# One-column activations that choose where ScalarE loads its function tables, in an eight-layer kernel

## The chip, the cores and the metric

The kernel runs on the 8 NeuronCores of one Trainium2 chip. Each core computes 4 of the 32 batch entries and exchanges nothing with the others. The metric is the device time of one execution in microseconds, that of the slowest core; lower is better.

## The reference

Eight sublayers stand one behind the other on `x` (32 x 64 x 128), each behind a layer norm and with a residual:

```python
x = x + L0_xattn(layernorm(x), ctx)      # 16-head attention
x = x + L0_ffn(layernorm(x))             # low-rank feed-forward, gelu
x = x + L1_xattn(layernorm(x), ctx)      # LSTM over the 64 steps, attention over ctx in each
x = x + L1_ffn(layernorm(x))             # 8 experts (top 1) and a shared one, silu
x = x + L2_xattn(layernorm(x), ctx, ctx) # mLSTM: log-sigmoid gates, exp, a norm for each head
x = x + L2_ffn(layernorm(x))             # quantised linear, depthwise conv, silu, linear
x = x + L3_xattn(ctx, ctx, layernorm(x)) # attention on sampled keys and values, 5 per head
x = x + L3_ffn(layernorm(x))             # 8 experts (top 2) and a shared one, silu

def _layernorm(x, axis=-1, eps=1e-05):
    m = jnp.mean(x, axis=axis, keepdims=True)
    v = jnp.var(x, axis=axis, keepdims=True)
    return (x - m) / jnp.sqrt(v + eps)
```

## The kernel before

A core holds its 4 x 64 tokens with the 128 features on the partitions (`x`, 128 x 256). Every engine has its own instruction stream, written out by generators that yield a place in time and are merged in that order; semaphores tie the streams together. An engine runs its own stream strictly in order.

**The order of the work.** Attention and feed-forward of layer 0 are computed for the first 16 time steps, then the recurrence of layer 1 begins: 64 steps (`l_step_tensor`, `l_step_vector`, `l_step_scalar`; ScalarE's part lies on lines 878 to 885). Beside its steps run the rest of layer 0 and the later layers for a first piece of the sequence (c = 0, 33 steps). Behind the last step `side_by_side` lays two works beside each other on each engine: the sampled attention of the first piece (`d7_scalar`, `d7_vector`, `d7_tensor`), and the later layers of the second piece (c = 1, 31 steps: norm4, experts, norm5, mLSTM, head norm, norm6, conv feed-forward, norm7). Then follow the sampled attention of the second piece and, behind a last norm over all 256 columns, the second expert layer (`last_scalar`).

**The norm.** `ln_tensor` multiplies by the centring matrix (L160), ScalarE squares the result (`ln_scalar`, L172), TensorE averages the squares over the partitions (L164), ScalarE takes the root (L174), and VectorE the reciprocal and the product (`ln_vector`, L177 and L182):

```python
nc.scalar.activation(ln_q[:, 0:cols], ps[:, LNB, 0:cols], ACT.Square).wait_op(ln_centred, n + 1, GE).then_inc(ln_squared, 1)
yield h + 1
nc.scalar.activation(ln_r[:, 0:cols], ps[:, LNB, 256:256 + cols], ACT.Sqrt, bias=eps[:, :]).wait_op(ln_var, n + 1, GE).then_inc(ln_std, 1)
```

Nine norms take this form: one over all tokens at the start, two of layer 0, five of the second piece (norm4, norm5, the head norm, norm6, norm7) and the last. The other norms take their root on GpSimd (`lnc_*`) and use nothing of ScalarE but a square and a copy. In norm7 and the last norm (`alone=True`) TensorE runs multiplications on a constant tile (L811) around the two of the norm.

**The tables.** ScalarE evaluates a function from a table that has to be loaded. No load is written in the kernel: the compiler puts one (ACT_TABLE_LOAD, under the line of the activation it serves) directly in front of the first activation that the table in place lacks. A load waits for no semaphore, the activation behind it does. `d7_scalar` has already one activation that serves nothing else (L1960, `d7_first`, an Exp of the one-column tile `eps_ln`).

**Behind norm5** comes `l5_scalar`, which writes the gates' Abs (L1565), Exp (L1566) and Ln (L1568); VectorE adds the gates before it (L1513), takes the result (L1522), and TensorE sums it over time (L1477). **Behind norm6** comes `b6_scalar`: a turned copy (L1727) that TensorE multiplies (L1668). Between these stand rows of the first piece's sampled attention: TensorE spreads positions (L1870), ScalarE takes Abs (L1976), VectorE turns it into a weight (L1939), and TensorE samples with it (L1855). After the fifth of a half VectorE computes the scores (L1916 to L1921), and ScalarE copies the values (L1966) and takes Exp (L1969).

Of the kernel before, what the change touches and what calls it, by code (L numbers as in the profile page):

```python
# [12 lines left out]
ACT = mybir.ActivationFunctionType  # L13
# [65 lines left out]
def build(nc, w, mask, out):  # L79
    ctx = ExitStack()  # L80
    with ctx:
        def sb(name, shape, dt=F32):
            return ctx.enter_context(nc.sbuf_tensor(name, shape, dt))
# [7 lines left out]
        for pack, parts in PACKS.items():  # L91
            tiles[pack] = sb("pack_" + pack, [128, sum(c for _, _, c in parts)])
            loaded[pack] = sem("loaded_" + pack)
            at = 0
# [15 lines left out]
        eps_ln, eps_head = sb("eps_ln", [128, 1]), sb("eps_head", [128, 1])  # L110
# [41 lines left out]
        def ln_index(c, which):  # L152
            if (c, which) == (0, 4):
                return 12
            if (c, which) == (1, 0):
                return 11
            return 7 + 5 * c + which
# [9 lines left out]
                pe.wait_ge(ln_std, n + 1)  # L167
                l_fill(5)

        def ln_scalar(act, h, n, cols, eps):  # L170
            yield h
            nc.scalar.activation(ln_q[:, 0:cols], ps[:, LNB, 0:cols], ACT.Square).wait_op(ln_centred, n + 1, GE).then_inc(ln_squared, 1)  # L172
            yield h + 1
            nc.scalar.activation(ln_r[:, 0:cols], ps[:, LNB, 256:256 + cols], ACT.Sqrt, bias=eps[:, :]).wait_op(ln_var, n + 1, GE).then_inc(ln_std, 1)  # L174
# [1811 lines left out]
        def width(c, second):  # L1986
            r0, r1 = (RANGE_B if second else RANGE_A)[c]
            return r0, r1, B * (r1 - r0)
# [129 lines left out]
        def later_scalar(act, c):  # L2118
            _, _, na = width(c, False)
            u = UNITS[c]  # L2120

            def norm(stage, which, cols, eps):
                if c == 0:
                    return lnc_scalar(act, u[stage], ln_index(c, which), cols)
                return ln_scalar(act, u[stage]["at"], ln_index(c, which), cols, eps)

            yield from norm("norm4", 0, na, eps_ln)
            if c == 0:
                yield from ms_scalar(act, u["mix4"])
            else:  # L2130
                yield from mx_scalar(act, u["mix4"]["at"], c)
            yield from norm("norm5", 1, na, eps_ln)
            yield from l5_scalar(act, u["lstm5"], c)
            yield from norm("heads5", 2, na, eps_head)
            yield from norm("norm6", 3, na, eps_ln)
            yield from b6_scalar(act, u["ffn6"], c)
            yield from norm("norm7", 4, NB, eps_ln)

# [331 lines left out]
```

## Time and profile before

| | |
|---|---|
| time of the kernel, median of 3 runs | 502.69 us (501.71 to 504.16) |
| the profiled execution: time, span of its slowest core | 502.26 us, 500.7 us (core 2) |
| spans of its 8 cores | 495.5 to 500.7 us |
| granted TensorE clock of the cores, mean | 0.826 to 0.862, core 2 0.830 |
| busy: TensorE matmul, VectorE, ScalarE, GpSimd | 389.4 (78%), 276.6 (55%), 165.4 (33%), 57.5 us (11%) |
| chain that ended last: TensorE, VectorE, ScalarE, issue | 46%, 27%, 16%, 9% |

The profiled execution is one run, taken on its slowest core. A granted clock of 1.00 is 2.4 GHz, one of 0.50 is 1.2 GHz. In the chain, each piece of time is put down to the work that the next one waited for; "issue" is time in which nothing that the profile shows was waited for.

### The profile page before, as it was taken

How to read it: one execution, taken by the hardware profiler on the slowest of the kernel's cores; microseconds unless marked ns; L12 is line 12 of the kernel's file. 1: busy time of each engine (PE TensorE's matmuls, PEld its weight loads, DVE VectorE, ACT ScalarE, POOL GpSimd, SP SyncE). 2: the span in 40 equal slices, each digit the busy share in tenths (PEclk: the TensorE clock that was granted, in tenths of full speed). 3: DMA queues.
4: the chain of work that ended last, by engine and by line, in shares of the span. 5: the costliest groups of instructions: out<-in, count | busy, mean ns of one | idle time of the engine just before them, and what ended most of it. 6: DMA issues, size and time to landing. Idle time of an engine off the chain costs nothing.

```text
span 500.7 us, 18271 instructions; the slowest of 8 cores (495.5 to 500.7 us)
## 1 busy us (share of the span) xinstructions
PE 389.4 (78%) x7780; PEld 261.7 (52%) x7780; DVE 276.6 (55%) x1066; ACT 165.4 (33%) x587; POOL 57.5 (11%) x183
## 2 busy tenths in 40 slices
PE   3476988787788888789989988886797865674797
PEld 2464455544545444566656544443686643452475
DVE  1321555656575566657755565665264456355754
ACT  2026253322434332323332233343215234352211
POOL 1540013322110001340012002000100000000000
PEclk9695599977899997979996679996578555977999
DMA  8200243342320000000000000000000000000000
GB/s 223 72 4 1 83 113 91 100 109 72 105 79 3 3 3 2 3 3 3 3 4 1 3 3 3 1 3 2 2 0 3 0 3 0 1 3 0 2 0 12
DMA packets 3825, 14.04 MB, mean 28 GB/s; under 512 B 544, under 2 KB 672, under 8 KB 3488
## 3 DMA queue, kind: packets, MB, share of 16 engines
q1 hardware_dynamic: 3744, 12.87, 9.1%
q8 instruction: 62, 1.02, 0.8%
q14 instruction: 19, 0.16, 0.1%
HBM read 12.73 MB, written 0.13 MB: 26 GB/s over the span
## 4 chain that ended last, share of the span: by engine, by line
PE 46%; DVE 27%; ACT 16%; issue 9%; DMA 2%; POOL 1%; POOLq 0%; SPq 0%; DVEq 0%
PE ps L817 5%; PE ps L811 4%; PE ps L828 4%; ACT l_p L882 4%; PE ps L848 4%; DVE l_uv L862 3%; DVE l_pt L871 3%; ACT l_tt L878 3%; PE ps L293 2%; DVE l_ct L864 2%; ACT l_tc L880 2%; DVE l_nmax L869 2%; DVE l_tt L863 2%; DVE l_hm L867 2%; DMA pack_attn<-in_attn 2%
## 5 line engine op out<-in xcount | busy, mean ns | idle before, releaser
L811 PE MATMUL ps<-l_fill 128*128 128x384 bf16 x222 | 55.9, 369 | 1.2 <-ACT ln_r L174 0.8
L828 PE MATMUL ps<-l_cq,l_hm 128*4 128x64 f32 x512 | 20.2, 234 | 24.2 <-DVE l_hm L867 24.0
L882 ACT ACTIVATE l_p<-ps,l_nmax 128x65 f32<-128x65 f32 x64 | 20.3, 317 | 53.4 <-DVE l_nmax L869 53.2
L862 DVE SCALAR_TENSOR_TENSOR l_uv<-l_tt 128x64 f32<-128x64 f32 x64 | 16.4, 256 | 35.8 <-ACT l_tt L878 35.7
L878 ACT ACTIVATE l_tt<-ps 128x96 f32<-128x96 f32 x64 | 16.1, 251 | 46.9 <-PE ps L817 46.2
L885 ACT ACTIVATE l_y<-ps,l_rcp 128x32 f32<-128x32 f32 x64 | 18.4, 288 | 39.6 <-PE ps L848 38.0
L817 PE MATMUL ps<-pack_lstm,l_attn 128*4 128x128 f32 x504 | 28.0, 298 | 2.8 <-DVE l_attn L874 1.4
L803 PE MATMUL ps<-pack_lstm,xn 128*4 128x128 f32 x512 | 29.2, 306 | 1.2 <-DVE xn L182 1.2
L811 PEld LDWEIGHTS ps<-l_fill 128*128 128x128 bf16 x222 | 20.0, 107 | 19.1 <-issue 11.0
L833 PE MATMUL ps<-pack_lstm,l_hm 128*32 128x128 f32 x512 | 29.2, 301 | 0.0
L870 DVE TENSOR_TENSOR l_ch<-l_cw,ps 128x256 f32<-128x256 f32 x64 | 27.0, 422 | 2.9 <-PE ps L833 2.8
L880 ACT ACTIVATE l_tc<-l_ct 128x4 f32<-128x4 f32 x64 | 13.2, 206 | 46.4 <-DVE l_ct L864 46.4
L838 PE MATMUL ps<-pack_lstm,l_hm 128*4 128x128 f32 x504 | 28.4, 299 | 0.0
L869 DVE TENSOR_REDUCE l_nmax<-ps 128x1 f32<-128x65 f32 x64 | 14.4, 225 | 23.5 <-PE ps L828 22.9
L874 DVE STREAM_TRANSPOSE l_attn<-l_y 128x32 f32<-128x32 f32 x64 | 13.5, 212 | 22.0 <-ACT l_y L885 21.4
L828 PEld LDWEIGHTS ps<-l_cq,l_hm 128*4 128x4 f32 x512 | 7.0, 84 | 34.1 <-DVE l_hm L867 33.2
L177 DVE RECIPROCAL ln_r<-ln_r 128x124 f32<-128x124 f32 (+3 forms) x9 | 9.3, 1031 | 28.1 <-ACT ln_r L174 28.1
L234 POOL TENSOR_SCALAR lnc_y<-lnc_v 64x2 int32<-64x2 int32 (+3 forms) x9 | 1.7, 187 | 199.5 <-DVE lnc_v L223 199.5
L848 PE MATMUL ps<-l_ch,l_pt 128*4 128x32 f32 x1024 | 20.2, 199 | 4.9 <-DVE l_pt L871 0.3
L841 PE MATMUL ps<-l_sum,pack_lstm 128*4 128x1 f32 x512 | 13.6, 165 | 12.2 <-ACT l_p L882 12.0
L841 PEld LDWEIGHTS ps<-l_sum,pack_lstm 128*4 128x4 f32 x512 | 7.2, 85 | 28.9 <-ACT l_p L882 26.8
L1976 ACT ACTIVATE shared<-ps,pack_mid 128x512 f32<-128x512 f32 x20 | 13.4, 686 | 13.5 <-PE ps L1870 13.3
(397 smaller groups left out, 867.0 us busy)
## 6 DMA issues: line engine op xcount, KB each, us to landing
pack_moe<-in_moe SPq DMA_DIRECT2D x16, 433.0 KB, 3.6
pack_lstm<-in_lstm SPq DMA_DIRECT2D x1, 1634.5 KB, 14.3
pack_attn<-in_attn SPq DMA_DIRECT2D x1, 1048.5 KB, 8.9
pack_mid<-in_mid SPq DMA_DIRECT2D x2, 485.5 KB, 3.5
pack_mid<-in_mid SPq DMA_DIRECT2D x2, 485.0 KB, 3.6
pack_first<-in_first SPq DMA_DIRECT2D x1, 448.0 KB, 4.0
pack_ffn<-in_ffn SPq DMA_DIRECT2D x1, 402.5 KB, 10.1
out_x<-pack_first SPq DMA_DIRECT2D x1, 128.0 KB, 1.9
```

What stands on the lines that cost most here:

```text
L803: nc.tensor.matmul(g[32 * j:32 * j + B], xn[:, t:TOK:T], w_x[:, j, :], start=True, stop=False)
L811: nc.tensor.matmul(ps[:, SC, 128:128 + FILL], l_fill16[:, 0:128], l_fill16[:, 0:FILL], start=True, stop=True)
L817: mm = nc.tensor.matmul(g[32 * j:32 * j + B], l_attn[:, t - 1, 0:B], w_a[:, j, :], start=False, stop=True)
L828: mm = nc.tensor.matmul(score[32 * j:32 * j + B, 0:T], l_hm[:, cut(j, B)], l_cq[:, cut(j, T)], start=False, stop=True)
L833: mm = nc.tensor.matmul(hpart[t % 2][32 * b:32 * b + 32], l_h[:, b:b + 1].broadcast_to([128, 32]), v["wout_h"], start=True, stop=True)
L838: nc.tensor.matmul(g[32 * j:32 * j + B], l_h, w_h[:, j, :], start=False, stop=False)
L848: mm = nc.tensor.matmul(ctxt[t % 2][32 * j:32 * j + B], l_pt[:, 32 * k:32 * k + B], l_ch[:, k, cut(j, 32)], start=k == 0, stop=k == 1)
L862: nc.vector.scalar_tensor_tensor(l_uv[:, :, :], l_tt[:, 0:2, :], 1.0, l_tt[:, 2:5:2, :], ALU.add, ALU.mult).wait_op(l_tanh_ready, t + 1, G ...
L869: nc.vector.tensor_reduce(l_nmax[:, :], score, AX.X, ALU.max, negate=True).wait_op(l_scored, t + 1, GE).then_inc(l_max_ready, 1)
L870: nc.vector.tensor_tensor(l_ch[:, :, :], l_cw[:, :, :], spread(hpart[t % 2], 1, 2), ALU.add).wait_op(l_hp_ready, t + 1, GE).then_inc(l_ch_ ...
L878: nc.scalar.activation(l_tt[:, 0:3, :].rearrange("p a b -> p (a b)"), gates_of(t)[:, 0:96], ACT.Tanh, scale=0.5).wait_op(l_gates_ready, t ...
L882: nc.scalar.activation(l_p[:, :], score, ACT.Exp, bias=l_nmax[:, :], accum_out=l_sum[:, :]).wait_op(l_max_ready, t + 1, GE).then_inc(l_exp ...
```

## The change

A helper `table(function)` writes an activation of one column: it reads the constant tile `eps_ln` and writes a column of a new tile `table_of` that nothing reads, with no semaphore. `ln_scalar` calls it with Sqrt in front of the square of a norm, unless `early` is set. For the second piece's norms 0, 1 and 3 (norm4, norm5, norm6) `early` is set: norm4's Sqrt call stands at the start of `later_scalar`, norm5's directly behind the experts, and norm6 has none, since it follows the head norm. A call with Exp stands behind norm5 and behind norm6 of the second piece. That is ten more activations on ScalarE (8 Sqrt, 2 Exp); nothing else is added, removed or moved.

```diff
@@ -167,8 +167,17 @@
                 pe.wait_ge(ln_std, n + 1)
                 l_fill(5)
 
-        def ln_scalar(act, h, n, cols, eps):
+        table_of = sb("table_of", [128, 16])
+        tables = itertools.count()
+
+        def table(function):
+            at = next(tables)
+            nc.scalar.activation(table_of[:, at:at + 1], eps_ln[:, :], function)
+
+        def ln_scalar(act, h, n, cols, eps, early=False):
             yield h
+            if not early:
+                table(ACT.Sqrt)
             nc.scalar.activation(ln_q[:, 0:cols], ps[:, LNB, 0:cols], ACT.Square).wait_op(ln_centred, n + 1, GE).then_inc(ln_squared, 1)
             yield h + 1
             nc.scalar.activation(ln_r[:, 0:cols], ps[:, LNB, 256:256 + cols], ACT.Sqrt, bias=eps[:, :]).wait_op(ln_var, n + 1, GE).then_inc(ln_std, 1)
@@ -2122,17 +2131,24 @@
             def norm(stage, which, cols, eps):
                 if c == 0:
                     return lnc_scalar(act, u[stage], ln_index(c, which), cols)
-                return ln_scalar(act, u[stage]["at"], ln_index(c, which), cols, eps)
-
+                return ln_scalar(act, u[stage]["at"], ln_index(c, which), cols, eps, early=which in (0, 1, 3))
+
+            if c == 1:
+                table(ACT.Sqrt)
             yield from norm("norm4", 0, na, eps_ln)
             if c == 0:
                 yield from ms_scalar(act, u["mix4"])
             else:
                 yield from mx_scalar(act, u["mix4"]["at"], c)
+                table(ACT.Sqrt)
             yield from norm("norm5", 1, na, eps_ln)
+            if c == 1:
+                table(ACT.Exp)
             yield from l5_scalar(act, u["lstm5"], c)
             yield from norm("heads5", 2, na, eps_head)
             yield from norm("norm6", 3, na, eps_ln)
+            if c == 1:
+                table(ACT.Exp)
             yield from b6_scalar(act, u["ffn6"], c)
             yield from norm("norm7", 4, NB, eps_ln)
 
```

Two places of ScalarE's order. Lines of the changed kernel are 9 higher than those of the kernel before in all that follows `table`: L1985 is L1976, L181 and L183 are L172 and L174. First ScalarE from the last experts of norm5's stage to the gates' Exp, before:

```order
L1057 ACTIVATE mx_th<-ps 128x248 x2
L1976 ACTIVATE shared<-ps,pack_mid 128x512 x2
L172 ACTIVATE ln_q<-ps 128x124
L174 ACTIVATE ln_r<-ps,eps_ln 128x124
L1976 ACTIVATE shared<-ps,pack_mid 128x512
L1565 ACTIVATE l_fa<-l_gate 128x8
L1566 ACTIVATE l_fa<-l_fa 128x8
```

The same place in the changed kernel (L175 is the added activation):

```order
L1066 ACTIVATE mx_th<-ps 128x248 x2
L175 ACTIVATE table_of<-eps_ln 128x1
L1985 ACTIVATE shared<-ps,pack_mid 128x512 x2
L181 ACTIVATE ln_q<-ps 128x124
L183 ACTIVATE ln_r<-ps,eps_ln 128x124
L175 ACTIVATE table_of<-eps_ln 128x1
L1985 ACTIVATE shared<-ps,pack_mid 128x512
L1574 ACTIVATE l_fa<-l_gate 128x8
L1575 ACTIVATE l_fa<-l_fa 128x8
```

The Sqrt call stands ahead of two Abs of the sampled attention, and the Exp call ahead of the third, of the gates' Abs and of the gates' Exp. Second, ScalarE from norm6 to the turned copy of the conv feed-forward, before:

```order
L172 ACTIVATE ln_q<-ps 128x124
L174 ACTIVATE ln_r<-ps,eps_ln 128x124
L1976 ACTIVATE shared<-ps,pack_mid 128x512
L1966 COPY shared<-ps 128x320
L1969 ACTIVATE d_sc<-d_sc 128x40
L1727 COPY b_xqt<-ps 128x124
```

and now:

```order
L181 ACTIVATE ln_q<-ps 128x124
L183 ACTIVATE ln_r<-ps,eps_ln 128x124
L175 ACTIVATE table_of<-eps_ln 128x1
L1985 ACTIVATE shared<-ps,pack_mid 128x512
L1975 COPY shared<-ps 128x320
L1978 ACTIVATE d_sc<-d_sc 128x40
L1736 COPY b_xqt<-ps 128x124
```

Here the Exp call stands ahead of an Abs and a copy of the sampled attention, where before the Exp of `d_sc` was the first that needed another table than the root.

## Rows read from the trace of the kernel before

The core is core 2, the slowest.

**Rows 1.** Groups of ScalarE by line: busy us, mean ns | idle before

```profile
L174 ACT ACT_TABLE_LOAD x7 | 9.0, 1283 | 0.1
```

**Rows 2.** Timeline, norm of the first feed-forward: start us, us, instruction [idle before <-releaser]

```profile
37.77 1.28 ACT L174 ACT_TABLE_LOAD   x1
...
37.81 0.69 PE L164 MATMUL ps<-ln_q,pack_first 128*128 128x64 f32 x2 [0.31 <-ACT ln_q L172]
39.07 0.31 ACT L174 ACTIVATE ln_r<-ps,eps_ln 128x64 f32<-128x64 f32 x1
```

**Rows 3.** Timeline around norm4 of the second piece

```profile
344.93 0.27 ACT L172 ACTIVATE ln_q<-ps 128x124 f32<-128x124 f32 x1 [1.90 <-PE ps L160]
...
347.15 1.28 ACT L174 ACT_TABLE_LOAD   x1
...
347.28 2.05 PE L1697 MATMUL ps<-b_hqt,pack_mid 128*128 128x128 f32 x8 [0.35 <-ACT b_hqt L1739]
...
350.20 0.29 DVE L1720 TENSOR_TENSOR pack_first<-ps,pack_first 128x128 f32<-128x128 f32 x1
```

**Rows 4.** Timeline around norm5 and the gates behind it

```profile
379.41 0.69 ACT L1976 ACTIVATE shared<-ps,pack_mid 128x512 f32<-128x512 f32 x1 [1.15 <-PE ps L1870]
...
380.13 0.43 DVE L1939 TENSOR_SCALAR shared<-shared 128x512 f32<-128x512 f32 x1 [0.91 <-ACT shared L1976]
...
381.94 0.48 PE L164 MATMUL ps<-ln_q,pack_first 128*128 128x124 f32 x2 [0.36 <-ACT ln_q L172]
...
383.20 0.36 ACT L174 ACTIVATE ln_r<-ps,eps_ln 128x124 f32<-128x124 f32 x1
383.46 0.68 ACT L1976 ACTIVATE shared<-ps,pack_mid 128x512 f32<-128x512 f32 x1
...
385.61 0.17 DVE L1513 TENSOR_TENSOR l_gate<-ps,l_gpre 128x16 f32<-128x16 f32 x1 [0.43 <-PE ps L1454]
...
386.05 1.28 ACT L1566 ACT_TABLE_LOAD   x1
...
388.05 0.60 PE L1477 MATMUL ps<-l_logf,pack_mid 128*128 128x8 f32 x2 [0.16 <-DVE l_logf L1522]
```

**Rows 5.** Timeline around the head norm, norm6 and the rows behind it

```profile
405.58 0.79 PE L164 MATMUL ps<-ln_q,pack_mid 128*128 128x124 f32 x2 [0.36 <-ACT ln_q L172]
...
406.84 0.36 ACT L174 ACTIVATE ln_r<-ps,eps_head 128x124 f32<-128x124 f32 x1
...
411.40 0.69 ACT L1976 ACTIVATE shared<-ps,pack_mid 128x512 f32<-128x512 f32 x1
...
413.41 0.42 DVE L1635 TENSOR_REDUCE b_amax<-ps 62x2 f32<-62x256 f32 x1 [0.46 <-PE ps L1656]
...
416.88 0.20 DVE L1921 TENSOR_TENSOR d_sc<-d_sc,d_mx 128x40 f32<-128x40 f32 x1
417.77 0.24 ACT L1969 ACTIVATE d_sc<-d_sc 128x40 f32<-128x40 f32 x1
```

**Rows 6.** Timeline around norm7

```profile
433.28 0.49 PE L164 MATMUL ps<-ln_q,pack_first 128*128 128x128 f32 x2 [0.20 <-ACT ln_q L172]
...
434.55 0.37 ACT L174 ACTIVATE ln_r<-ps,eps_ln 128x128 f32<-128x128 f32 x1
...
436.22 0.20 ACT L1960 ACTIVATE d_first<-eps_ln 128x1 f32<-128x1 f32 x1
```

**Rows 7.** Timeline around the last norm

```profile
461.60 1.22 PE L164 MATMUL ps<-ln_q,pack_first 128*128 128x256 f32 x2 [0.15 <-ACT ln_q L172]
...
462.86 0.47 ACT L174 ACTIVATE ln_r<-ps,eps_ln 128x256 f32<-128x256 f32 x1
```

**Rows 8.** Busy time by stretch: five engines, then granted clock, DMA share, GB/s

```profile
385.00:391.00 6.00, 5.84 (x89) 5.08 (x90) 2.14 (x9) 2.49 (x5) 0.00 (x0) 0.54 0.01 3
```

**Rows 9.** The same for line 878: ACT busy, clock; five recurrence steps each

```profile
266.70:292.00 25.30, 1.26 (x5) 0.57 0.01 2
296.20:317.80 21.60, 1.26 (x5) 1.00 0.01 3
```

## The prediction

> **What bounds the kernel now.** I read the chain of waits first. No engine is full: TensorE is busy for 78% of the span, and the chain passes through TensorE, VectorE and ScalarE in turn. So time is lost wherever the next engine of the chain waits, and a wait on ScalarE counts although ScalarE is busy for only 33%. Second, the groups by line: seven of the nine roots of line 174 have a table load directly ahead, of 1283 ns each [rows 1]. Seven times 1.28 us is 9.0 us, 1.8% of the span; the question is how much of that is really waited for. So third, the timeline around every load. A load waits for no semaphore: it starts as soon as the activation before it is done. Where ScalarE then has to wait anyway, the load is hidden. Between square and root it is hidden only in part, since TensorE's averaging (L164) runs at the same time.
>
> **How a norm gains.** In the last norm the averaging takes 1.22 us, ends at 462.82, and the root starts at 462.86, 0.04 us behind it [rows 7]. That is what a root does that isn't held up by its load. I put every other root 0.04 us behind the end of its averaging and take the difference to where it stands.
>
> - The two norms of the first feed-forward and behind it (one is shown, both measure the same): averaging ends at 38.50, the root could start at 38.54 and starts at 39.07 [rows 2]. 0.53 us each, **1.06 us** for both. They lie ahead of the recurrence with nothing beside them.
> - norm4: here the root waits for a copy that stands between square and root on ScalarE, and its load starts only behind that copy, at 347.15 [rows 3]. Without the load the root comes 1.30 us earlier. But what the chain takes next is L1720 on VectorE, behind the norm's product, and it needs the product L1697 of TensorE, which runs from 347.28 for 2.05 us, to 349.33 [rows 3]. L1720 moves from 350.20 to 349.37: **0.83 us**. What is late next is that product.
> - norm5: averaging ends at 382.42, so the root moves from 383.20 to 382.46, 0.74 us [rows 4].
> - head norm: averaging ends at 406.37, root from 406.84 to 406.41 [rows 5]: **0.43 us**.
> - norm7: averaging ends at 433.77, root from 434.55 to 433.81 [rows 6]: **0.74 us**.
> - norm6 has no load before and none now; the first norm has one that ends long before the data: both nothing. The last norm: **0**, since averaging at this clock is as long as the load [rows 7]. If it ran at the full clock it would be half as long, so the bounds are 0 and 0.61 us.
>
> **What the new activations cost.** Ten activations of one column. The nearest row is L1960, the same form on the same tile: 0.20 us [rows 6]. A moved load and its activation thus take 1.28 + 0.20 = 1.48 us of ScalarE. Ahead of norm4's square ScalarE sits idle for 1.90 us [rows 3], so they fit; the squares of the feed-forward, of the head norm, of norm7 and of the last norm have more. Cover gone, each would cost up to 1.48 us. Three calls do not stand in idle time that size:
>
> - *Sqrt ahead of norm5.* It stands ahead of two Abs of the sampled attention. ScalarE is idle for 1.15 us ahead of the first, which starts at 379.41 [rows 4]. So load and activation start at 378.26, and with some 0.05 us between instructions the Abs starts at 379.79, 0.38 us late. VectorE's L1939 waits for it [rows 4], TensorE samples behind that, and the norm's centring is queued behind the sampling. I let the whole 0.38 us through: norm5 gains 0.74 - 0.38 = 0.36 us.
> - *Exp behind norm5.* Before, the load for the gates' Exp starts at 386.05 and ends at 387.33 [rows 4], in the open. Now the root ends at 382.46 + 0.38 + 0.36 = 383.20 and load plus activation hold ScalarE until 384.71. The third Abs (0.68 us), which stood at 383.46, ends at 385.39; L1939 behind it (0.43 us) ends at 385.85. On VectorE the gates' sum L1513 is queued behind that: 385.87 where it stood at 385.61. The Exp could start 0.44 us later, as now its load does: 386.31, which is 1.02 us ahead of 387.33. But TensorE waits only 0.16 us ahead of L1477, the first product that needs it [rows 4]; until then TensorE is busy with the keys and with sampling. So at L1477 TensorE, shifted by 0.36, gains 0.16 more: **0.52 us** for norm5 and the gates together. Late next: TensorE's own stream. Bounds: 0 (the delays behind the Abs eat all) and 0.74 + 1.28 = 2.02 us. I take 0.52, since it follows row by row.
> - *Exp behind norm6.* Before, the Exp of `d_sc` is ready when L1921 ends, at 417.08, and starts at 417.77 behind its load; the turned copy that TensorE waits for is queued behind it [rows 5]. Without the load it is 0.66 us earlier. But now the Abs that stands at 411.40 comes 1.48 us later and ends at 413.57; L1939 behind it ends at 414.03, and L1635, at 413.41 now, is queued behind that on VectorE [rows 5]: 0.62 us late, with all of the quantisation that the chain runs through. Left: **0.04 us**, between -0.62 and +0.66.
>
> The Trainium skill (ScalarE: Activation LUTs, "What ACT_TABLE_LOAD costs") counts a drain of 1.38 us beside the load of 1.28 for a switch. The trace doesn't show it: the load of 37.77 ends at 39.05 and the root starts at 39.07 [rows 2]. By that rule the two Exp calls and norm5's Sqrt call would each hold the Abs behind them for 1.38 us more, an estimate from the page that brings the sum below to about nothing.
>
> **The sum.** 1.06 + 0.83 + 0.52 + 0.43 + 0.04 + 0.74 + 0 = 3.62 us. The lower bounds give 1.06 + 0.83 + 0 + 0.43 - 0.62 + 0.74 + 0 = 2.44, the upper ones 1.06 + 1.30 + 2.02 + 0.43 + 0.66 + 0.74 + 0.61 = 6.82. The profiled execution took 502.26 us, 0.43 below the median of 502.69; I take the sum off the median: **499.1 us**, with its own range of 498.0 to 500.3.
>
> **The rivals.**
>
> 1. *The order costs nothing.* The Abs rows have slack that I don't see, and the gates' load counts in full: 502.7 - 6.8 = 495.9 us. Against it: VectorE's and TensorE's queues behind each Abs are strict, and 0.16 us of waiting at L1477 cannot give 1.28. Chance 0.10.
> 2. *TensorE's clock holds behind norm5.* The granted clock is 0.54 between 385 and 391 with TensorE busy for 5.84 of 6 us [rows 8]; it falls behind the wait for norm5, and that wait gets shorter. If that stretch ran at the full clock, its 5.84 us would be 2.9: 496.2 us. Against it: most of the wait stays (reciprocal and product of VectorE). Chance 0.10.
> 3. *The clock is lost in the recurrence: slower than before.* Five steps at a mean clock of 0.57 take 25.30 us, five at 1.00 take 21.60 [rows 9], 0.74 us a step. The first two norms move the whole recurrence by 1.06 us against whatever decides the clock. If five more steps fall to the lower clock, the gain is gone; seven, as long as the stretch shown and half as much again, cost 5.2 us: 504.3 us. For it: the cores' spans lie 5.2 us apart with their clocks at 0.826 to 0.862. Against it: no wait of TensorE in a step gets longer. Chance 0.14.
> 4. *The change doesn't do what it says*: the activations are dropped, as nothing reads them, or the load stays where it was: 502.7 us. Against it: L1960's result isn't read either, and it is in the trace [rows 6]. Chance 0.04.
> 5. *A load holds ScalarE for longer than its record.* At twice 1.28 us the first Abs comes 1.28 later, L1477 0.78 later than in my sum (387.03 + 1.28 against 387.53), and L1635 1.28 later: 3.3 us, 502.4 us. The drain that the Trainium skill counts (ScalarE: Activation LUTs, "What ACT_TABLE_LOAD costs") would be such a hold. Against it: no root starts later than 0.02 us behind its load [rows 2]. Chance 0.03.
>
> **The numbers.** My forecast has 0.50, the rivals 0.10, 0.10, 0.14, 0.04 and 0.03; 0.09 is left for smaller losses of clock that land between 500.2 and 502.6. A difference of 0.5% (2.5 us) is about what can be told from none. Faster than 500.2: 0.46 of my case and rivals 1 and 2, 0.66. Slower than 505.2: half of rival 3, 0.07. Between: 0.27. The range goes from rival 1's 495.9 to 502.6; outside are rival 3, half of rival 4 and what may fall below rival 1.
>
> **What would show it.** Right: no load between any square and its root; roots 0.04 us behind the averaging; first and third Abs around norm5 some 0.4 and 1 us late against their neighbours; L1513 and L1635 directly behind L1939; L1477 without a wait; the recurrence starting 1.06 us earlier. Wrong: a load still on the root's line, a square waiting for a load, a gap of more than 0.1 us behind a load, or a recurrence that takes longer from its first step to its last than before.

## The result and the profile after

The changed kernel takes **497.46 us** (median of 4 runs, 495.24 to 499.41) against 502.2 us before (4 runs, 501.3 to 504.16): a ratio of 0.990, 95% interval 0.986 to 0.993. It is faster, by 1.0%. The forecast was 499.1 us with a range of 495.9 to 502.6: the sign is right, the time is in the range, and the gain came out larger, 4.7 us where the sum, taken off the 502.69 us then known, had 3.6. The profiled execution took 497.18 us; its slowest core is core 6, with a span of 495.6 us against 500.7 us for core 2 before. Line numbers below are those of the changed kernel: the root is L183 (before L174), the square L181, the reciprocal L186, and what stands behind `ln_scalar` is 9 higher (L1939 is L1948, L1477 is L1486, L1635 is L1644).

The groups of ScalarE by line show that the loads went where the change puts them:

```profile
L175 ACT ACT_TABLE_LOAD x10 | 12.8, 1283 | 1.5 <-DVE eps_head L2336 1.3
...
L175 ACT ACTIVATE table_of<-eps_ln 128x1 f32<-128x1 f32 x10 | 2.0, 203 | 0.1
```

Against [rows 1]: none of the seven loads is left on the root's line. Ten stand on the line of the new call, one for each call: the seven, the two of the Exp, and the first norm's, which was not in [rows 1] since it stands elsewhere. As many loads as before, of the same 1283 ns; each new activation takes 0.20 us, as L1960 did in [rows 6].

Now the stretches of [rows 2 to 7], on core 6. The columns are start us, us, instruction and, in brackets, the idle time before it and who ended it. The norm of the first feed-forward:

```profile
37.02 0.22 ACT L181 ACTIVATE ln_q<-ps 128x64 f32<-128x64 f32 x1 [1.60 <-PE ps L160]
...
37.30 0.43 PE L164 MATMUL ps<-ln_q,pack_first 128*128 128x64 f32 x2 [0.31 <-ACT ln_q L181]
...
37.77 0.31 ACT L183 ACTIVATE ln_r<-ps,eps_ln 128x64 f32<-128x64 f32 x1 [0.53 <-PE ps L164]
```

The root's releaser is now the averaging, 37.30 + 0.43 = 37.73, and it starts 0.04 us behind it, as the prediction had it. It is 0.75 us behind the square; before it was 1.54 us, on every core. The averaging takes 0.43 us here, for the clock falls only behind it. Before, too, it took 0.43 us on five of the eight cores, and 0.69 only on the three whose clock had fallen by then, core 2 of [rows 2] among them. Core 0 before:

```profile
37.11 0.43 PE L164 MATMUL ps<-ln_q,pack_first 128*128 128x64 f32 x2 [0.31 <-ACT ln_q L172]
```

Norm4 of the second piece:

```profile
343.51 0.27 ACT L181 ACTIVATE ln_q<-ps 128x124 f32<-128x124 f32 x1 [0.39 <-PE ps L160]
...
345.60 0.37 ACT L183 ACTIVATE ln_r<-ps,eps_ln 128x124 f32<-128x124 f32 x1
...
345.85 2.05 PE L1706 MATMUL ps<-b_hqt,pack_mid 128*128 128x128 f32 x8 [0.34 <-ACT b_hqt L1748]
...
346.97 0.29 DVE L191 TENSOR_TENSOR mx_xn<-ps,ln_r 128x124 f32<-128x124 f32 x1
...
347.94 0.29 DVE L1729 TENSOR_TENSOR pack_first<-ps,pack_first 128x128 f32<-128x128 f32 x1 [0.68 <-PE ps L1706]
```

L1729 is 4.43 us behind the square where L1720 was 350.20 - 344.93 = 5.27 us behind it [rows 3]. The norm's own product is ready at 347.26, and L1729 still waits 0.68 us for TensorE's L1706: this is the wait that was forecast as late next. Norm5 and the gates:

```profile
376.41 0.67 ACT L1985 ACTIVATE shared<-ps,pack_mid 128x512 f32<-128x512 f32 x1
377.65 0.69 ACT L1985 ACTIVATE shared<-ps,pack_mid 128x512 f32<-128x512 f32 x1 [0.56 <-PE ps L1879]
378.60 0.27 ACT L181 ACTIVATE ln_q<-ps 128x124 f32<-128x124 f32 x1 [0.27 <-PE ps L160]
...
379.45 0.36 ACT L183 ACTIVATE ln_r<-ps,eps_ln 128x124 f32<-128x124 f32 x1 [0.57 <-PE ps L164]
379.83 1.28 ACT L175 ACT_TABLE_LOAD   x1
...
381.12 0.20 ACT L175 ACTIVATE table_of<-eps_ln 128x1 f32<-128x1 f32 x1
381.23 0.67 ACT L1985 ACTIVATE shared<-ps,pack_mid 128x512 f32<-128x512 f32 x1
381.68 0.86 PE L1472 MATMUL ps<-l_xn,l_k 128*128 128x62 f32 x6
381.94 0.43 DVE L1948 TENSOR_SCALAR shared<-shared 128x512 f32<-128x512 f32 x1 [0.84 <-ACT shared L1985]
382.28 0.17 DVE L1522 TENSOR_TENSOR l_gate<-ps,l_gpre 128x16 f32<-128x16 f32 x1
382.38 0.39 PE L1879 MATMUL ps<-d_ixt,d_sel 120*128 120x128 bf16 x4
...
382.69 0.46 PE L1864 MATMUL ps<-d_kvb,shared 128*32 128x32 f32 x32
382.72 0.21 ACT L1575 ACTIVATE l_fa<-l_fa 128x8 f32<-128x8 f32 x1
...
383.42 0.39 PE L1486 MATMUL ps<-l_logf,pack_mid 128*128 128x8 f32 x2 [0.27 <-DVE l_logf L1531]
```

The queueing is as forecast: root, load, activation, third Abs, L1948, and the gates' sum L1522 directly behind it, with no idle time in front. But the gates' Exp (L1575) comes 4.12 us behind the square, where it was 387.33 - 381.62 = 5.71 us, and L1486 starts at 4.82 us where L1477 was at 388.05 - 381.62 = 6.43. That is 1.61 us, not the 0.90 of the forecast (0.74 of the norm and 0.16 of the wait). The windows below say why. They are the first three stretches of 2 us behind norm5's square: us, busy time of TensorE, its weight loads, VectorE, ScalarE and GpSimd, then TensorE's granted clock (1.00 is 2.4 GHz, 0.50 is 1.2 GHz), DMA share, GB/s. Before, from 381.62:

```profile
381.62:383.62 2.00, 1.10 (x38) 0.87 (x38) 0.21 (x2) 1.97 (x4) 0.00 (x0) 1.00 0.00 0
383.62:385.62 2.00, 0.63 (x6) 0.66 (x6) 1.54 (x4) 0.53 (x1) 0.00 (x0) 0.98 0.00 0
385.62:387.62 2.00, 2.00 (x38) 1.80 (x41) 0.17 (x1) 1.74 (x4) 0.00 (x0) 0.50 0.03 8
```

and after, from 378.60:

```profile
378.60:380.60 2.00, 1.10 (x38) 0.87 (x38) 0.95 (x2) 1.41 (x3) 0.00 (x0) 1.00 0.00 0
380.60:382.60 2.00, 1.36 (x14) 1.38 (x14) 0.97 (x4) 1.41 (x4) 0.00 (x0) 1.00 0.00 0
382.60:384.60 2.00, 1.46 (x58) 1.15 (x59) 0.74 (x4) 1.08 (x4) 0.00 (x0) 0.88 0.03 8
```

Before, TensorE was at the upper level until 3.9 us behind the square and at the lower from there on. After, the second stretch has 1.36 us of TensorE's work where it had 0.63 us, and the clock falls at 5.5 us. So the rows between norm and gates, which had stood at half clock (L1463 x6 at 1.44, L1870 at 0.63, L1855 at 0.66 us), now run at full clock (0.86, 0.39, 0.46 us in the rows above). Two things moved: these rows come 0.73 us earlier with the norm, and the fall comes 1.6 us later. The rows had been the cover of the gates' load. At full clock they cover less, and the load would be in the open. L1486 was forecast to start without a wait; it waits 0.27 us.

Behind norm6, the load in its new place, the Abs behind it and VectorE's rows behind that:

```profile
404.61 0.27 ACT L181 ACTIVATE ln_q<-ps 128x124 f32<-128x124 f32 x1 [1.86 <-PE ps L160]
...
406.15 1.28 ACT L175 ACT_TABLE_LOAD   x1
...
407.56 0.67 ACT L1985 ACTIVATE shared<-ps,pack_mid 128x512 f32<-128x512 f32 x1
...
408.26 0.43 DVE L1948 TENSOR_SCALAR shared<-shared 128x512 f32<-128x512 f32 x1 [0.84 <-ACT shared L1985]
408.60 0.41 DVE L1644 TENSOR_REDUCE b_amax<-ps 62x2 f32<-62x256 f32 x1
```

Norm7 and the last norm:

```profile
427.88 0.49 PE L164 MATMUL ps<-ln_q,pack_first 128*128 128x128 f32 x2 [0.20 <-ACT ln_q L181]
428.41 0.37 ACT L183 ACTIVATE ln_r<-ps,eps_ln 128x128 f32<-128x128 f32 x1 [0.58 <-PE ps L164]
...
454.97 1.22 PE L164 MATMUL ps<-ln_q,pack_first 128*128 128x256 f32 x2 [0.15 <-ACT ln_q L181]
456.23 0.47 ACT L183 ACTIVATE ln_r<-ps,eps_ln 128x256 f32<-128x256 f32 x1 [1.31 <-PE ps L164]
```

In both the root stands 0.04 us behind the end of its averaging. And the chain's intervals, which add up to the span. They run from the square of one norm to that of the next, since every norm has one. First the slowest core of each profile, then the mean over all eight cores (us):

| from square to square | core 2 before | core 6 after | mean before | mean after | forecast |
|---|---|---|---|---|---|
| start to first ff norm | 37.53 | 37.02 | 36.94 | 36.71 | 0 |
| the two ff norms | 8.64 | 7.74 | 8.64 | 7.84 | -0.53 |
| second ff norm, recurrence, up to norm4 | 298.76 | 298.75 | 296.61 | 296.26 | -0.53 |
| norm4 to norm7 of piece one | 6.51 | 5.66 | 6.51 | 5.68 | -0.83 |
| to norm5 | 30.18 | 29.43 | 30.03 | 29.35 | +0.38 |
| norm5 to head norm | 23.63 | 21.89 | 23.63 | 22.09 | -0.90 |
| head norm to norm6 | 4.56 | 4.12 | 4.56 | 4.12 | -0.43 |
| norm6 to norm7 | 23.14 | 22.94 | 23.32 | 22.87 | -0.04 |
| norm7 to last norm | 28.22 | 26.99 | 28.40 | 26.78 | -0.74 |
| last norm to end | 39.56 | 41.11 | 39.43 | 40.49 | 0 |
| span | 500.7 | 495.6 | 498.07 | 492.19 | -3.62 |

Every row but the recurrence's and the end's gains what was forecast or more, most of all the two around norm5. The recurrence's row hides the second norm's half microsecond in its own spread: its eight cores lie between 294.16 and 298.79 us before and between 293.55 and 298.75 after. The 0.23 us of the first row, in which nothing waited for a load, is scatter as well: the cores' starts lie between 35.9 and 38.1 us. One row loses, the end. In the end stretch the changed kernel falls to the lower clock for some 3 us on five of eight cores, as here on core 6:

```profile
466.50:468.50 2.00, 0.70 (x4) 0.24 (x4) 1.30 (x8) 0.00 (x0) 0.00 (x0) 1.00 0.00 0
468.50:470.50 2.00, 1.37 (x4) 0.96 (x5) 1.28 (x4) 0.00 (x0) 0.00 (x0) 0.74 0.00 0
470.50:472.50 2.00, 2.00 (x6) 1.62 (x5) 0.69 (x1) 0.00 (x0) 0.00 (x0) 0.50 0.00 0
```

On the three cores without it the stretch takes 39.4 us, as on every core before. That shorter waits cause this fall is not shown: run 1 below, in which no load moves, has 40.8 us or more there on four of its cores, and run 2 has 41.0 on two.

### The profile page after: what moved, and what is told of

Its sections match the earlier page's. It is cut to its first block, busy times and chain, and to the rows that moved or that the text cites. A ratio compares the mean times of both kernels' runs of the same rounds, so it can differ in the third digit from the quotient of the medians.

```text
span 495.6 us, 18281 instructions; the slowest of 8 cores (490.2 to 495.6 us)
## 1 busy us (share of the span) xinstructions
PE 388.4 (78%) x7780; PEld 259.9 (52%) x7780; DVE 276.3 (56%) x1066; ACT 167.0 (34%) x597; POOL 57.1 (12%) x183
## 3 DMA queue, kind: packets, MB, share of 16 engines
q8 instruction: 62, 1.02, 0.9%
## 4 chain that ended last, share of the span: by engine, by line
PE 47%; DVE 26%; ACT 15%; issue 9%; DMA 2%; POOL 1%; POOLq 0%; SPq 0%; DVEq 0%
PE ps L826 5%; PE ps L820 4%; PE ps L837 4%; PE ps L857 4%; ACT l_p L891 4%; DVE l_uv L871 3%; DVE l_pt L880 3%; ACT l_tt L887 3%; PE ps L302 2%; DVE l_ct L873 2%; ACT l_tc L889 2%; DVE l_nmax L878 2%; DVE l_tt L872 2%; DVE l_hm L876 2%; DMA pack_attn<-in_attn 2%
## 5 line engine op out<-in xcount | busy, mean ns | idle before, releaser
L820 PE MATMUL ps<-l_fill 128*128 128x384 bf16 x222 | 57.0, 376 | 0.4
L878 DVE TENSOR_REDUCE l_nmax<-ps 128x1 f32<-128x65 f32 x64 | 14.4, 226 | 23.8 <-PE ps L837 23.2
L883 DVE STREAM_TRANSPOSE l_attn<-l_y 128x32 f32<-128x32 f32 x64 | 13.5, 211 | 22.1 <-ACT l_y L894 21.6
L186 DVE RECIPROCAL ln_r<-ln_r 128x124 f32<-128x124 f32 (+3 forms) x9 | 9.3, 1031 | 23.5 <-ACT ln_r L183 23.5
L876 DVE SCALAR_TENSOR_TENSOR l_hm<-l_ot,l_tc 128x4 f32<-128x4 f32 x64 | 11.1, 173 | 11.4 <-ACT l_tc L889 11.4
## 6 DMA issues: line engine op xcount, KB each, us to landing
pack_lstm<-in_lstm SPq DMA_DIRECT2D x1, 1634.5 KB, 14.5
```

What stands on the lines that cost most here:

```text
L820: nc.tensor.matmul(ps[:, SC, 128:128 + FILL], l_fill16[:, 0:128], l_fill16[:, 0:FILL], start=True, stop=True)
L878: nc.vector.tensor_reduce(l_nmax[:, :], score, AX.X, ALU.max, negate=True).wait_op(l_scored, t + 1, GE).then_inc(l_max_ready, 1)
```

## The experiments

My theory after the profile: the chain gains what the loads had held up, and the clock adds to it or takes from it where shorter waits move its falls. Its rivals in words: the added activations act by themselves; the clock behind norm5 needs the shift that the first two norms give; the gates' load never counted, and the clock alone gave what norm5 gained over the forecast. Every ratio is against the kernel before.

**1. The calls without the loads.**

```diff
-            nc.scalar.activation(table_of[:, at:at + 1], eps_ln[:, :], function)
+            nc.scalar.activation(table_of[:, at:at + 1], eps_ln[:, :], ACT.Square)
```

> All ten added activations stay, each as a Square, which needs no table of its own, so no load moves. Theory Q (a moved load gains only what the engine next in line waited for; added rows in idle time cost nothing): nine loads stay between square and root or ahead of the Exps, time within 0.3% of the kernel before (about 502), square to square 8.64 us in the feed-forward, norm4 to its follower 6.5, norm5 to head norm 23.6. Rival A (ten more instructions cost something by themselves): 10 x 0.2 = 2 us slower, 504. Rival C (the gain comes from the timing of the clock, not from the loads): part of the 5 us gain shows here too.

Measured: 502.3 us against 502.37, ratio 0.9996 (0.998 to 1.001). The ten activations are in the trace, at a mean of 0.199 us; seven loads are back on the root's line, and the intervals up to the last norm are those of before (norm5 to head norm 23.79 against 23.63, norm7 to last 28.20 against 28.40 in the mean). The end is not: it takes 40.8 to 45.2 us on four cores, 39.4 on the others. The activations themselves cost nothing that the time shows (their 2 us in a row would be 0.4%), and the difference comes from where the loads stand. The first rival falls.

**2. The first three norms alone**, and **3. all but those.**

```diff
-            if not early:
+            if not early and n < 3:
```

together with the four calls of the second piece taken out; and in the other kernel

```diff
-            if not early:
+            if not early and n >= 3:
```

> Only the Sqrt calls of the first three norms stay. Theory Q: square to square in the feed-forward falls from 8.64 to 7.85 us as in the full change, the start of the recurrence comes some 1.1 to 1.3 us earlier, and norm4 to follower stays 6.5, norm5 to head norm 23.6, head norm to norm6 4.56, norm7 to last norm 28.5: time about 501.1. Rival C: moving the whole recurrence against the clock changes intervals that hold no edit, so those behind norm5 or norm7 move by 1 us or more though nothing in them is edited.

> The calls of the first three norms are left out, all others stay. Theory Q: feed-forward back at 8.64 us, norm4 to follower 5.67, norm5 to head norm 21.9 to 22.8, head norm to norm6 4.13, norm6 to norm7 22.9 as in the full change; time 498 to 499.5. If the gain of 1.7 us between norm5 and head norm and of 1.6 us between norm7 and the last norm needs the shift by the first norms (rival C), they fall to 0.9 and 0.74 here.

Measured: 500.5 us, ratio 0.997 (0.995 to 0.999), and 498.31 us, 0.993 (0.991 to 0.995). The two gains, 0.3% and 0.7%, add up to the 1.0% of the change. With the ff norms alone their interval is 7.87 us in the mean as in the change, and the rest is near that of before (norm5 to head norm 23.79, norm7 to last norm 28.08 against 28.40). With the second piece alone, norm5 to head norm takes 21.9 to 22.05 us on five cores and 23.15 on three, norm7 to last norm 27.4. So the gain around norm5 needs no shift from the first norms: the second rival falls.

**4. Without the two Exp calls.** The lines `if c == 1:` / `table(ACT.Exp)` in front of `l5_scalar` and `b6_scalar` are taken out.

```diff
             yield from norm("norm5", 1, na, eps_ln)
-            if c == 1:
-                table(ACT.Exp)
             yield from l5_scalar(act, u["lstm5"], c)
```

> Both Exp calls are left out, all Sqrt calls stay. Theory Q: norm5 to head norm loses no more than 0.2 to 0.3 us (the gates' sum isn't held back, but its Exp waits for its load again), so 22.1 instead of 21.9; norm6 to norm7 goes from 22.94 back to 23.19; time at most 0.5 us above the full change. Rival P (a load in the open counts in full, the order costs nothing): 1.28 us more between norm5 and head norm and 0.66 between norm6 and norm7, 1.9 us above the full change.

Measured: 498.29 us, ratio 0.993 (0.991 to 0.995). This run decides about norm5, for its cores differ in where the clock fell. On core 0 it fell 5.5 us behind the square at 371.33, as in the change:

```profile
374.60 0.17 DVE L1522 TENSOR_TENSOR l_gate<-ps,l_gpre 128x16 f32<-128x16 f32 x1 [0.43 <-PE ps L1463]
...
375.03 1.28 ACT L1575 ACT_TABLE_LOAD   x1
...
377.03 0.59 PE L1486 MATMUL ps<-l_logf,pack_mid 128*128 128x8 f32 x2 [1.14 <-DVE l_logf L1531]
```

and on core 1 already 2.4 us behind the square at 382.09:

```profile
385.77 0.17 DVE L1522 TENSOR_TENSOR l_gate<-ps,l_gpre 128x16 f32<-128x16 f32 x1 [0.84 <-PE ps L1463]
...
386.20 1.28 ACT L1575 ACT_TABLE_LOAD   x1
...
388.20 0.60 PE L1486 MATMUL ps<-l_logf,pack_mid 128*128 128x8 f32 x2
```

With the gates' rows at half clock no wait of L1486 is shown (0.09 us lie ahead of it): TensorE's own rows cover the load. With them at full clock TensorE waits 1.14 us. The two intervals to the head norm are 22.90 and 23.32 us; in the change they are 21.90 where the clock fell at 5.5 us and 23.15 where it fell at 2.4 us (core 5). So the Exp call is worth **1.00 us with the gates' rows at full clock and 0.17 us with them at half clock**. The forecast's 0.16 fits the second case, but that takes a fall earlier than the kernel before had. On core 3 the clock fell at 4.1 us behind the square at 377.76, about where it fell before, and yet:

```profile
380.85 0.86 PE L1472 MATMUL ps<-l_xn,l_k 128*128 128x62 f32 x6
...
383.47 0.59 PE L1486 MATMUL ps<-l_logf,pack_mid 128*128 128x8 f32 x2 [0.95 <-DVE l_logf L1531]
```

L1472 starts 3.09 us behind the square, where L1463 started 385.43 - 381.62 = 3.81 us behind it on core 2 before, and so it still runs at full clock: the norm's own 0.74 us carries the rows in front of a fall that has not moved. The interval here is 22.91 us; with the call and a fall at 3.9 to 4.0 us it is 22.05 on two cores of run 3 and 22.21 on one of run 6, so the call is worth 0.7 to 0.86 us there. The third rival falls too: with the clock's fall at one and the same place the call makes 0.7 to 1.0 us of difference, and with the late fall but no call the interval is only 0.73 us shorter than before's 23.63, about what the root's 0.74 gives by itself.

My expectation missed here: it let the two calls be worth at most 0.5 us of the whole time, and the ratios differ by some 1.8 us, nearer to rival P's 1.9, though their intervals overlap.

Behind norm6, the turned copy (L1736) that TensorE waits for comes 8.09 us behind the square without the call, 7.82 with it, on every core: the call gains 0.27 us, not 0.04. Norm6 to norm7 doesn't show it in this run (22.82 to 22.87 us on the cores with the fall at 5.5 us, against 22.94 in the change); TensorE has 1.0 us less at the lower level there.

**5. The Exp calls one place later**, behind the Abs instead of in front of it; the two calls of the change are taken out.

```diff
             yield u["abs"]
+            if c == 1:
+                table(ACT.Exp)
             nc.scalar.activation(fa, f, ACT.Abs).wait_op(l5_gcopied, c + 1, GE).then_inc(l5_abs, 1)
...
             yield h + d7_chunk(NK, 1)
+            if c == 0:
+                table(ACT.Exp)
             copy_values(1)
```

> All ten calls stay, but each Exp call stands one place later: behind norm5 between the sampled attention's Abs and the gates' Abs (ScalarE idle there for 1.68 us), behind norm6 between the Abs and the copy of the values (idle 3.9 us). Theory Q (the calls cost what they hold back: 0.4 us at the gates' sum and 0.4 us at the maximum behind norm6): norm5 to head norm 21.9 -> 21.5, norm6 to norm7 22.94 -> 22.2 to 22.5, time about 0.8 to 1.1 us below the full change. Rival P (the order costs nothing): both intervals stay at 21.9 and 22.9, same time as the full change.

Measured: 496.29 us, ratio 0.989 (0.986 to 0.991), no different from the change. Locally it does all that the rows promise: the gates' Exp comes 3.71 us behind the square (4.12 in the change), the interval to the head norm is 21.6 us on six cores, and the turned copy behind norm6 comes at 7.43 us, the full 0.66 us below 8.09. But norm6 to norm7 takes 23.45 us on five cores (22.94 in the change), and norm7 to the last norm 28.6 us: of these 52 us, TensorE has 34.9 us at the lower clock where in the change it has 22 to 26. My expectation, 0.8 to 1.1 us less time, missed: the clock takes back what the order gave.

**6. The gates' Exp call without the one behind norm6.**

```diff
             yield from norm("norm6", 3, na, eps_ln)
-            if c == 1:
-                table(ACT.Exp)
             yield from b6_scalar(act, u["ffn6"], c)
```

> The Exp call behind norm6 is left out, the one behind norm5 stays. Theory Q: norm5 to head norm as in the full change (21.9 or 22.05), norm6 to norm7 22.8 as without both calls, so the call behind norm6 is worth -0.2 to +0.1 us and the one behind norm5 1.0 to 1.2. Rival P: norm6 to norm7 0.66 us longer than with the call, 23.6.

Measured: 496.16 us, ratio 0.989 (0.986 to 0.992). The turned copy is back at 8.09 us; cores with 21.9 us behind norm5 have 23.2 us from norm6 to norm7 instead of 22.94, the 0.27. It doesn't show in the total: the call behind norm6 is below what the measurement can tell. I had expected 22.8 us, and rival P 23.6; the 23.2 lies between.

**7. Norm5's Sqrt call at the square** instead of ahead of the two Abs, where it is taken out.

```diff
-                return ln_scalar(act, u[stage]["at"], ln_index(c, which), cols, eps, early=which in (0, 1, 3))
+                return ln_scalar(act, u[stage]["at"], ln_index(c, which), cols, eps, early=which in (0, 3))
```

> norm5's Sqrt call stands directly ahead of its square, behind the two Abs, where ScalarE was idle for only 0.26 us. Theory Q: the square comes 1.2 us late, so norm7's square of the first piece to norm5's square is 30.4 to 30.7 instead of 29.4, and 0.26 us of the Abs' delay is given back; norm5 to head norm at most 0.5 us shorter or unchanged; time 0.7 to 1.2 us above the full change. Rival P: where the call stands is the same, since the load is off the root: no difference.

Measured: 499.17 us, ratio 0.995 (0.993 to 0.997), half of the gain lost. The load now stands between the last Abs and the square, which is 30.5 us behind the norm7 before it instead of 29.4: 1.1 of the 1.48 us are in the open. What was not expected: the clock then falls 1.4 us behind the square on six cores, and the interval to the head norm is 23.14 us instead of 21.90. TensorE had stood idle for the load just before (core 0, square at 373.67):

```profile
372.00:374.00 2.00, 0.49 (x10) 0.31 (x3) 0.43 (x1) 1.90 (x4) 0.00 (x0) 1.00 0.00 0
374.00:376.00 2.00, 1.08 (x38) 0.86 (x38) 1.06 (x2) 1.48 (x2) 0.00 (x0) 0.76 0.00 0
```

The run also prices the call's place in the change. With it ahead of the two Abs, the first of them is 27.24 us behind the norm7 before it; without it 27.15 us, with a clock that rises 0.33 us later, worth half of that. That makes the call's delay 0.09 + 0.16 = 0.25 us, an estimate, where 0.38 was forecast.

**8. Three loads behind norm6.**

```diff
             if c == 1:
                 table(ACT.Exp)
+                table(ACT.Sqrt)
+                table(ACT.Exp)
             yield from b6_scalar(act, u["ffn6"], c)
```

> Behind norm6 stand Exp, Sqrt and Exp calls instead of one Exp: two more loads and activations, 2.97 us more of ScalarE ahead of the Abs. Theory Q: the Abs starts at 5.9 instead of 2.95 us behind norm6's square, VectorE's maximum L1644 behind it 2.97 us later (3.99 -> 6.95), and norm6 to norm7 grows from 22.9 to 25.8 or 25.9. Rival P (the Abs has slack, as it belongs to the sampled attention): growth under 1 us.

Measured: 500.02 us, ratio 0.997 (0.995 to 0.999), 3.8 us worse than the change at its ratio. Core 0:

```profile
404.08 1.28 ACT L175 ACT_TABLE_LOAD   x1
405.37 0.20 ACT L175 ACTIVATE table_of<-eps_ln 128x1 f32<-128x1 f32 x1
405.58 1.28 ACT L175 ACT_TABLE_LOAD   x1
...
408.49 0.67 ACT L1985 ACTIVATE shared<-ps,pack_mid 128x512 f32<-128x512 f32 x1
```

One load with its activation takes 405.58 - 404.08 = 1.50 us, two more take 3.00, and the turned copy comes 10.83 instead of 7.82 us behind the square: 3.01. So this place is on the path for all that is put there. Norm6 to norm7 takes 25.5 to 26.0 us on four cores, near the 25.8 to 25.9 expected, and 27.1 on the other four, where TensorE has some 4 us more at the lower level. And the activation starts 0.01 us behind the end of its load: nothing is left in which rival 5's longer hold could stand.

**9. Filling TensorE's wait behind norm5** with six products of a constant tile, **10. the same with the gates' call behind the Abs** (the one behind norm6 stays), and **11. ten such products in the kernel before.**

```diff
             nq = 2 * (a1 - a0)
+            if c == 1:
+                for _ in range(6):
+                    nc.tensor.matmul(ps[:, 7, 128:128 + FILL], l_fill16[:, 0:128], l_fill16[:, 0:FILL], start=True, stop=True)
             pe.wait_ge(ln_done, ln_index(c, 1) + 1)
```

> The full change, and six multiplications on the constant tile in front of the gates of norm5, where TensorE waits for 1.2 us (norm5's square + 1.4 to 2.6 us). No load moves. Theory K (the part of the gain that the loads don't explain is the clock, which falls after the wait for norm5): the fall, 5.5 us (or 2.2 to 2.5 us) behind norm5's square, comes later, and norm5 to head norm becomes shorter than 21.9 us by up to 3 or 4; the gates' Exp stays at 4.12 us behind the square. Rival L (the clock has nothing to do with it, the interval is set by the loads): 21.9 stays.

> As the last one, with the Exp call behind norm5 one place later, behind the Abs (the one behind norm6 stays where the change has it). Gates' Exp 3.71 us behind norm5's square instead of 4.12; norm6 to the turned copy 7.82. If theories Q and K both hold, norm5 to head norm is 0.3 to 0.4 us below the run before, and the time the lowest of all, 494 to 496.

> The kernel before, with ten such multiplications in front of the gates, where TensorE waits for 1.95 us. No load moves at all. Theory K: the clock's fall at 4.0 us behind norm5's square comes later and norm5 to head norm falls below 23.63, though gates' Exp is held by its load until 5.7 us behind the square; the load is then in the open for TensorE (a wait at L1477 of about 1 us, not 0.16). Rival L: 23.63 stays and the wait at L1477 too.

Measured: 498.03 us (0.991, 0.990 to 0.993), 498.33 us (0.992, 0.990 to 0.994) and 501.64 us (0.999, 0.997 to 1.001). None is faster than its counterpart without the products, and two expectations missed. In run 9 the fall was to come later and the interval to shrink. The clock falls 5.5 to 5.8 us behind the square on seven cores, as in the change, and 8.3 us behind it on one, and the intervals are 21.7 to 21.9 us. On five cores norm6 to norm7 takes 24.15 us and norm7 to the last 28.2 us, where the change has 22.94 and 26.99 above. That the products cause it is not shown: two cores of run 3, which has none, take 24.17 and 28.1 us. Run 10 was to be the fastest of all; it has 21.5 to 21.65 us behind norm5 and the same 24 and 28 us later, and one core where the clock falls only 11.0 us behind the square (19.59 us to the head norm). Run 11 is the counterpart of run 4. Its clock falls 6.2 us or later behind the square instead of at 4.0, on four cores at 7.4 to 7.6 us, and there the interval only goes from 23.63 to between 23.36 and 23.50 us, for the load is now in the open (core 0):

```profile
379.67 1.28 ACT L1569 ACT_TABLE_LOAD   x1
...
381.67 0.39 PE L1480 MATMUL ps<-l_logf,pack_mid 128*128 128x8 f32 x2 [1.14 <-DVE l_logf L1525]
```

L1480 is L1477 of before with three lines added; its wait was 0.16 us [rows 4] and is 1.14. The profile of the kernel before had such a core: on core 4 the clock fell 5.0 us behind the square, and the interval is 23.64 us all the same.

```profile
384.66 0.60 PE L1477 MATMUL ps<-l_logf,pack_mid 128*128 128x8 f32 x2 [1.03 <-DVE l_logf L1522]
```

So the late clock without the call is worth 0 to 0.3 us, the call with the gates' rows at half clock 0.17 (run 4), and the call with them at full clock, wholly or for the most part, 0.7 to 1.0.

## Why the prediction was right, and where it was mis-sized

**Right as they stand.**

- *Norm4*: 0.83 forecast, 0.84 measured, with the predicted wait for L1706 next.
- *Head norm*: 0.43 against 0.43 to 0.44.
- *Norm7*: the root was 434.55 - 433.28 = 1.27 us behind the start of the averaging [rows 6] and is 428.41 - 427.88 = 0.53 now: 0.74 as forecast.
- *Last norm*: nothing. Averaging takes 1.22 us, as in [rows 7], and the root starts 0.04 us behind it, as before; the upper bound of 0.61 didn't come.
- *The second ff norm*: square to root 1.54 to 1.00 us, 0.54 against 0.53 at its own root.
- *What the calls cost elsewhere*: nothing (run 1). The order behind both Exp calls, with L1522 and L1644 directly behind L1948, is as described.

**Mis-sized.**

- *The first ff norm*: 0.53 forecast, 0.79 measured. "Averaging ends at 38.50" was taken from core 2 alone, whose averaging stood at half clock with 0.69 us. On five cores before, and on seven after, it runs at full clock, 0.43 us, and the 0.26 between the two is the 0.69 less 0.43. While the load stood ahead of the root this made no difference (1.54 us on every core, averaging at either clock); without it the root follows the averaging, and core 3 after, with the averaging at half clock, gained the forecast's 0.54.
- *The gates' Exp*, the largest miss. The step that failed is "TensorE waits only 0.16 us ahead of L1477". The wait is what is left over from a cover, and the cover was at half clock: L1463, L1870 and L1855 took 1.44 + 0.63 + 0.66 = 2.73 us and now take 0.86 + 0.39 + 0.46 = 1.71. I shifted them by 0.36 us and kept their length. With these rows at half clock the call is worth 0.17 us (run 4, core 1); with the clock that the change brings, 1.00 us; and with the fall about where it was before still 0.7 to 0.86 (run 4, core 3), since the earlier norm alone carries the rows in front of it. Rival 1 had the load in full for this place, and against it I put that 0.16 cannot give 1.28: true only while the rows stand at half clock. The bound of 2.02 us did hold it. Core 4 before, with its wait of 1.03 us at L1477, had the warning in it.
- *Norm5's Sqrt call*: 0.38 us late forecast, some 0.25 measured, and not seen in the interval, which gets 0.68 us shorter. The rest is the clock again: behind norm7 of piece one it rises after 14.5 us where it had risen after 17.1. Two cores on which it rises at about the same place show the delay itself: core 4 before (after 13.1 us) has 28.60 us to norm5, core 1 after (13.3 us) 28.93, of which the later rise explains about 0.07, again an estimate.
- *The Exp behind norm6*: 0.04 forecast, 0.27 measured (runs 4 and 6). I let L1635 be 0.62 us late, with the Abs 1.48 late and L1939's whole 0.43 us ahead of it. In the rows the Abs, which stood 1.59 us behind norm6's square, now stands at 407.56 - 404.61 = 2.95 us: 1.36 late, since it starts 0.11 us behind the start of the activation ahead of it. And L1644 starts 0.34 us behind the start of L1948, at 3.99 us where L1635 had 3.60: 0.39 late. 0.66 - 0.39 = 0.27 is what is left. Run 5, with no Abs in the way, gave the whole 0.66.

**The clock.** Rival 2 (it holds behind norm5) came half true: it falls at 4.8 to 5.6 us behind the square on seven cores, where it had fallen at 3.9 to 4.0 on seven; most of the 6 us that I priced stay at the lower level. Rival 3 (lost in the recurrence) did not come: that stretch is 298.76 and 298.75 us on the two slowest cores, and 0.35 us shorter in the mean. Where the clock does differ is behind the recurrence. There the change has less half clock from norm7 to the last norm (5 to 10 us instead of 10.8 to 14.8) and more at the end. In the means, the table's rows behind norm6 give 0.45 + 1.62 - 1.05 = 1.02 us, of which the Exp call and norm7's root explain 0.27 + 0.74 = 1.01. So the clock's gains and losses there cancel to nothing, while single stretches moved by up to 1.05 us for it. The cancelling is luck: nothing in the prediction had it. Rivals 4 and 5 fell with the profile and with run 8.

The Trainium skill (ScalarE: Activation LUTs, "What ACT_TABLE_LOAD costs") counts a drain of 1.38 us beside the load of 1.28 us for every switch. The rows of run 8 disagree on the drain: from one load to the next it is 1.50 us, which is 1.28 + 0.20 and 0.02 between them. The measurement decides, and a switch costs 1.28 us here.

**What adds up.** The mean span is 5.88 us shorter in these two executions: the rows up to norm4 give 0.23 + 0.80 + 0.35, norm4 0.83, the way to norm5 0.68, norm5 and the gates 1.54, the head norm 0.44, and what stands behind norm6 1.02, 5.89 with rounding. Of the 2.26 us by which that passes the sum of 3.62, the two rows around norm5 have 0.68 + 0.38 and 1.54 - 0.90, 1.70 together. The medians of the whole runs differ by 4.7 us.

**Open.** What decides at which instruction the clock falls or rises. It stands elsewhere in kernels whose waits differ by one microsecond, but also on the cores of one kernel (2.2 to 5.6 us behind norm5's square in run 4): run 7 lost 1.2 us behind norm5 with a wait just in front of it, and most cores of run 5 lost in norm6 to norm7 after gaining in the stretch ahead. The runs do not show a rule by which I could have said so beforehand. Also not tried: to fill the waits behind norm6 and at the end, where the clock is now lost.

## What to carry to other kernels

A table load costs what is waited for, and it starts as soon as the engine is free: a one-column activation of the next table's function, put where the engine idles anyway, moves it there for 0.20 us. Read, for each load, what the next engine does meanwhile; where that cover is TensorE at half clock, price the load twice, once with the cover at each clock, for the same edit that shortens a wait can move the clock, or move the cover in front of a fall that stays. Read more than one core for it: the slowest core's clock is one case of several. Watch what is queued behind the new place: the same load two instructions further down (run 7) cost half of the gain, and one before an instruction that others wait for gives back part of what it frees.

## What the runs showed of the hardware that was not expected

- The place where the granted clock falls differs by microseconds between kernels and between cores of one run, and a stretch that keeps it can be followed by one that loses it. Behind norm5 TensorE's fall stood at 1.4, 2.4, 4.0, 5.5, 7.4 or 11.0 us behind the same instruction, and with the gates' load out of the way the interval to the head norm was 19.6 us on the one core with the fall at 11.0 us (run 10), 21.5 to 22.2 with a fall at 3.9 to 8.3 us, and 22.85 to 23.4 with one at 0.4 to 2.9 us.
- Two changes of a kernel that each gain in their stretch need not add up: run 5 gained 0.3 us and 0.4 us more than the change in two places and was not measurably faster.
- VectorE's rows overlap in the record: L1644 starts 0.34 us behind the start of L1948, which is recorded with 0.43 us. Counting whole records put it 0.09 us late, and the same holds for ScalarE's L1985, 0.11 us behind the start of an activation of 0.20 us.
